# Normalising on GpSimd, output copies on ScalarE, fills on SyncE and row statistics ahead of their stage in an attention and mixture-of-experts kernel

## What was changed

The output that TensorE has turned is copied from PSUM by ScalarE (`take_out`); VectorE keeps only the reciprocal of the sums (`invert_sums`); GpSimd multiplies and adds (`normalise`), after every second piece of weights from the tenth on, and the units that are left when the pieces are done come behind them. The fills are issued by SyncE, one in each unit. SyncE loads the sum rows of the first three batches during the last two units, and VectorE takes their statistics there (`load_pre`, `stats_pre`). The gate weights are loaded, turned and split at the start of the program. In the feed-forward stage only the last four of 16 tiles have their statistics taken; the square roots are taken in two operations instead of four.

```diff
+            def wait_bank(engine, at):
+                if at < 2:
+                    return
+                if m_key[at - 2][0] == "max":
+                    engine.wait_ge(s_mfree, max_at[m_key[at - 2]])
+                else:
+                    engine.wait_ge(s_ofree, m_key[at - 2][1] + 1)
...
                     def store(u):
                         b, k = u // UN, u % UN
-                        sp.wait_ge(s_mfree, m_at["out", u] + 1)
+                        sp.wait_ge(s_ob, u + 1)
                         dst = sum_d[(b + 1) * S:(b + 2) * S, k * G * HD:(k + 1) * G * HD]
                         sp.dma_start(dst.rearrange("(t p) c -> p t c", p=P), ob[:, u % 2]).then_inc(s_store[u % 2], 16)
+
+                    def fill(f):
+                        e, c = divmod(f, 4)
+                        share = SHARE * P
+                        sp.dma_start(xs_d[N + e * share:N + (e + 1) * share, c * cq:(c + 1) * cq].rearrange("(t p) c -> p t c", p=P),
+                                     zrow[:, c // 3].unsqueeze(1).to_broadcast([P, SHARE, cq])).then_inc(s_fill, 16)
+
+                    def load_pre(first):
+                        if first == 0:
+                            sp.wait_ge(s_pv, ST * UN * (B - 1))
+                            for i in range(2):
+                                sp.wait_ge(s_store[i], 16 * (UN * (B - 1) // 2))
+                        for n in range(first, first + 3):
+                            if n >= 3:
+                                sp.wait_ge(s_bst2, n - 2)
+                            sp.dma_start(pre[:, n % 3], sum_d[S + n * P:S + (n + 1) * P, :]).then_inc(s_pre[n % 3], 16)
...
                             send_row(u + 1)
                         if u:
                             load_x(u)
+                        if u >= UNITS - 2:
+                            load_pre(6 * (u - UNITS + 2))
                         if u:
                             store(u - 1)
+                        if u >= UNITS - 2:
+                            load_pre(6 * (u - UNITS + 2) + 3)
+                        if u == 0:
+                            sp.wait_ge(s_zero, 3)
+                        if u < 4 * E:
+                            fill(u)
                     store(UNITS - 1)
+                    sp.wait_ge(s_fill, 16 * 4 * E)
...
-                    def normalise(u):
-                        at = m_at["out", u]
-                        dve.wait_ge(s_mready, at + 1)
-                        o = psM[:, at % 2, 0].rearrange("p (t g c) -> p t g c", t=ST, g=G)
-                        to = ob[:, u % 2].rearrange("p t (g d) -> p t g d", g=G)
-                        nc.vector.reciprocal(rec[:], o[:, :, :, HD]).then_inc(s_rec, 1)
-                        dve.wait_ge(s_rec, u + 1)
-                        nc.vector.tensor_tensor(o[:, :, :, 0:HD], o[:, :, :, 0:HD],
-                                                rec[:].unsqueeze(3).to_broadcast([P, ST, G, HD]),
-                                                ALU.mult).then_inc(s_scaled, 1)
-                        dve.wait_ge(s_scaled, u + 1)
-                        dve.wait_ge(s_x[u % 2], 16 * (u // 2 + 1))
-                        nc.vector.tensor_tensor(to, to, o[:, :, :, 0:HD], ALU.add).then_inc(s_mfree, 1)
+                    def invert_sums(u):
+                        dve.wait_ge(s_ofree, u + 1)
+                        if u:
+                            dve.wait_ge(s_scaled, u)
+                        nc.vector.reciprocal(rec[:], on[:, u % 2, :, :, HD]).then_inc(s_rec, 1)
...
+                        if u == 0:
+                            dve.wait_ge(s_gT2, 1)
+                            nc.vector.tensor_scalar_mul(gwf[:], psG, W_SCALE).then_inc(s_gwf, 1)
+                            dve.wait_ge(s_gwf, 1)
+                            nc.vector.tensor_copy(gwx[:, :, 0], gwf[:]).then_inc(s_gwh, 1)
+                            dve.wait_ge(s_gwh, 1)
+                            nc.vector.tensor_tensor(gwx[:, :, 1], gwf[:], gwx[:, :, 0], ALU.subtract).then_inc(s_gwx, 1)
+
+                    def stats_pre(first):
+                        for n in range(first, first + 3):
+                            dve.wait_ge(s_pre[n % 3], 16 * (n // 3 + 1))
+                            if n >= 4:
+                                dve.wait_ge(s_mv2, n - 3)
+                            nc.vector.bn_stats(bst[:, n % 4], pre[:, n % 3]).then_inc(s_bst2, 1)
+                        for n in range(first, first + 3):
+                            dve.wait_ge(s_bst2, n + 1)
+                            nc.vector.bn_aggr(mv2[:, n], bst[:, n % 4]).then_inc(s_mv2, 1)
+
                     for u in range(UNITS):
                         for t in range(ST):
                             for h in range(HALF):
                                 if u + 2 < UNITS:
                                     maximum(u + 2, t, h)
-                                if t == 2 and h == 0 and u:
-                                    normalise(u - 1)
-                    normalise(UNITS - 1)
+                                if t == 3 and h == 0 and u:
+                                    invert_sums(u - 1)
+                                if u >= UNITS - 2 and h == 0 and t % 3 == 0:
+                                    stats_pre(6 * (u - UNITS + 2) + t)
+                    invert_sums(UNITS - 1)
...
+                    def take_out(u):
+                        at = m_at["out", u]
+                        act.wait_ge(s_mready, at + 1)
+                        if u >= 2:
+                            act.wait_ge(s_ob, u - 1)
+                        o = psM[:, at % 2, 0].rearrange("p (t g c) -> p t g c", t=ST, g=G)
+                        nc.scalar.activation(on[:, u % 2], o[:, :, :, 0:VW], ACT.Copy).then_inc(s_ofree, 1)
...
+                            if t == 2 and u:
+                                take_out(u - 1)
                     copy_out(UNITS - 1)
+                    take_out(UNITS - 1)
...
+                    LEAD = 9
...
-                    def fill(f):
-                        e, c = divmod(f, 4)
-                        share = SHARE * P
-                        pool.dma_start(xs_d[N + e * share:N + (e + 1) * share, c * cq:(c + 1) * cq].rearrange("(t p) c -> p t c", p=P),
-                                       zrow[:, c // 3].unsqueeze(1).to_broadcast([P, SHARE, cq])).then_inc(s_zd, 16)
+                    def normalise(u):
+                        pool.wait_ge(s_rec, u + 1)
+                        o = on[:, u % 2, :, :, 0:HD]
+                        nc.gpsimd.tensor_tensor(o, o, rec[:].unsqueeze(3).to_broadcast([P, ST, G, HD]),
+                                                ALU.mult).then_inc(s_scaled, 1)
+                        pool.wait_ge(s_scaled, u + 1)
+                        pool.wait_ge(s_x[u % 2], 16 * (u // 2 + 1))
+                        to = ob[:, u % 2].rearrange("p t (g d) -> p t g d", g=G)
+                        nc.gpsimd.tensor_tensor(to, to, o, ALU.add).then_inc(s_ob, 1)
...
                         split(p)
                         if p + 2 < PIECES:
                             fetch(p + 2)
-                        if p % 2 == 0:
-                            fill(p // 2)
+                        if p >= LEAD and (p - LEAD) % 2 == 0:
+                            normalise((p - LEAD) // 2)
+                    for u in range((PIECES - 1 - LEAD) // 2 + 1, UNITS):
+                        normalise(u)
                     pool.wait_ge(s_wlo, PIECES)
...
-                    sp.dma_start(gw, gate_w).then_inc(s_gw, 16)
-                    for n in range(NT):
+                    for n in [0, *range(PRE, NT), *range(1, PRE)]:
                         sp.dma_start(xr[:, n, 0:D], row_of(n)).then_inc(s_row[n], 16)
...
                     act.wait_ge(s_cst, 1)
+                    deviation(0, PRE)
+                    high(0)
+                    deviation(PRE, NT)
                     act.wait_ge(s_zero, 1)
-                    deviation(0)
                     nc.scalar.activation(warm[:], eps[:], ACT.Silu)
                     for i in range(ST):
                         q = job_of[i]
-                        high(q)
+                        if i:
+                            high(q)
                         high(q + 1)
                         silu(i)
                         high(q + 2)
                         high(q + 3)
                         high_g(i)
-                        if i + 1 < ST:
-                            deviation(i + 1)
-                            nc.scalar.activation(warm[:], eps[:], ACT.Silu)
                     high(job_of[ST])
...
-                    stats(0)
-                    for n in range(1, ST):
+                    invert(0, PRE)
+                    norm(0)
+                    for n in range(PRE, NT):
                         stats(n)
-                        aggregate(n - 1)
-                    aggregate(ST - 1)
-                    dve.wait_ge(s_gT2, 1)
```

(123 more changed lines are left out.)

## The computation

```python
x = x + _L0_xattn_ref(_layernorm(x), ctx_512, ctx_512)   # x (4, 512, 512), ctx (4, 512, 128)
x = x + _L0_ffn_ref(_layernorm(x), gate_w, w1, w2, w3, sw1, sw2, sw3)

# attention: 32 query heads of 16, 8 key heads, each shared by 4 query heads; no mask
scores = einsum('bkgsd,bktd->bkgst', qh, kh) / sqrt(16)
out = einsum('bkgst,bktd->bkgsd', softmax(scores), vh)

# feed-forward: 8 experts of width 352, the best 2 for each of 2048 rows, and a shared one
scores = sigmoid(xt @ gate_w.T)
top_scores, top_idx = top_k(scores, 2)
top_scores = top_scores / (sum(top_scores) + 1e-20) * 2.5
y = einsum('eth,ehd->etd', silu(xt @ w1[e]) * (xt @ w3[e]), w2)
out = sum over the two experts of (score * y) + silu(xt @ sw1) * (xt @ sw3) @ sw2
```

## Where the time went without the edit

| | us |
|---|---|
| time, median of 3 runs (lowest, highest) | 853.89 (853.53, 854.14) |
| the profiled execution's own time | 854.67 |
| its span | 853.0 |
| TensorE matmuls busy, whole span | 737.2 |
| VectorE busy, whole span | 535.1 |
| ScalarE busy, whole span | 453.3 |
| GpSimd busy, whole span | 441.5 |
| from 170 to 250 us: TensorE, VectorE, ScalarE, GpSimd busy | 73.42, 73.74, 66.14, 71.75 |
| from 440 to 460 us: the same four | 10.83, 10.79, 7.48, 0.43 |

### Its profile

One profiled execution on the slowest core, in us unless ns is written; L12 is line 12 of the kernel. 1 busy time (PEld: TensorE's weight loads), 2 busy tenths in 40 slices (PEclk: granted clock), 3 DMA queues, 4 the chain that ended last, 5 costly groups with the idle time before them and its releaser, 6 DMA issues. The chain is left out here.

```text
span 853.0 us, 16255 instructions
## 1 busy us (share of the span) xinstructions
PE 737.2 (86%) x5776; PEld 358.7 (42%) x5776; DVE 535.1 (63%) x860; ACT 453.3 (53%) x864; POOL 441.5 (52%) x416
## 2 busy tenths in 40 slices
PE   2457999999999999999838698969999999999996
PEld 1321232222222232222215465635666666666663
DVE  8978999999999999999426666422223232232322
ACT  3533888888888888888833541212333233333331
POOL 5647999999899999989300004630222222222220
PEclk9999999999999999999977889988999999999999
DMA  7584454455545454453242104762354443444527
GB/s 246 156 238 133 134 148 139 139 140 139 137 134 153 130 148 141 128 147 102 62 136 112 38 25 169 261 216 50 75 96 79 82 94 76 89 85 79 97 38 246
DMA packets 84443, 107.40 MB, mean 126 GB/s; under 512 B 41880, under 2 KB 53720, under 8 KB 84304
## 3 DMA queue, kind: packets, MB, share of 16 engines
q1 hardware_dynamic: 66128, 56.35, 23.9%
q0 software_dynamic: 17664, 49.77, 22.1%
q10 hardware_dynamic: 576, 0.26, 0.1%
HBM read 60.45 MB, written 49.17 MB: 129 GB/s over the span
## 5 line engine op out<-in xcount | busy, mean ns | idle before, releaser
L406 DVE TENSOR_REDUCE nmax<-psM 128x2 f32<-128x1024 f32 x256 | 300.9, 1220 | 24.8 <-PE psM L297 24.5
L481 ACT ACTIVATE pr<-psS 128x512 f32<-128x512 f32 x512 | 276.2, 592 | 70.4 <-PE psS L320 67.9
L331 PE MATMUL psO<-pr,va 128*32 128x256 f32 x2048 | 165.1, 394 | 9.0 <-ACT ot L495 8.2
L802 POOL DMA_INDIRECT sum_scratch<-yo,num x39 | 60.7, 1557 | 206.6 <-ACT yo L982 190.0
L864 PE MATMUL psH<-W,xh 128*128 (+1 forms) x440 | 137.6, 320 | 3.5 <-issue 2.2
L864 PE MATMUL psU<-W,xh 128*128 (+1 forms) x440 | 137.6, 320 | 0.0
L297 PE MATMUL psM<-ks,qs 48*128 48x512 f16 x512 | 107.9, 402 | 28.3 <-DVE ob L420 20.1
L1044 DVE SCALAR_TENSOR_TENSOR gg<-psU,gg 128x352 f32<-128x352 f32 x55 | 28.8, 524 | 146.0 <-ACT gg L964 146.0
L964 ACT ACTIVATE gg<-psH 128x352 f32<-128x352 f32 x55 | 25.5, 464 | 169.0 <-PE psU L864 169.0
L320 PE MATMUL psS<-qs,ks 49*128 49x512 f16 x512 | 106.2, 389 | 0.0
L890 PE MATMUL psY<-W,gh 128*128 (+1 forms) x330 | 101.2, 389 | 4.1 <-ACT gh L970 2.4
(11 more groups left out here) (138 smaller groups left out, 890.4 us busy)
## 6 DMA issues: line engine op xcount, KB each, us to landing
wst<-in_L_ffn_w_dram POOLq DMA_DIRECT2D x32, 352.0 KB, 3.7
slots_in_scratch<-zrow POOLq DMA_DIRECT2D x32, 322.5 KB, 4.7
xt<-slots_in_scratch SPq DMA_DIRECT2D x39, 258.0 KB, 3.0
q_scratch<-W SPq DMA_DIRECT2D x24, 256.0 KB
qs<-q_scratch SPq DMA_DIRECT2D x64, 96.0 KB, 2.5
xr<-sum_scratch SPq DMA_DIRECT2D x19, 256.0 KB, 4.8
W<-in_x_dram SPq DMA_DIRECT2D x16, 256.0 KB, 8.3
ob<-in_x_dram SPq DMA_DIRECT2D x32, 128.0 KB, 2.8
```

The costliest lines, as they stand in the source:

```text
L331: last = nc.tensor.matmul(psO[32 * g:32 * g + 32, cols], va[:, u // UN * ST + t, k * VW:k * VW + 32], pr[:, t % 2, g, cols], start=(t == 0 ...
L406: nc.vector.tensor_reduce(to, psM[:, at % 2], AX.X, ALU.max, negate=True).then_inc(s_mfree, 1)
L481: nc.scalar.activation(pr[:, t % 2, g], psS[at % 3][:], ACT.Exp, scale=SCALE / Q_SCALE).then_inc(s_sfree, 1)
L802: nc.gpsimd.indirect_dma_start(out=sum_d, out_offset=bass.IndirectOffsetOnAxis(ap=num[:, r % 4].bitcast(U32), axis=0), in_=yo[:, (K_ROUTED ...
```

## Measured

Slower: a run takes 2.4% more time than it did.

The changed kernel takes 875.20 us (median of 4 runs, 871.25 to 876.35), the kernel before 854.01 us beside it. The ratio is 1.0241, 95% interval 1.0206 to 1.0276: 2.4% slower, about 21 us. The profiled execution is the shortest of the four, 871.25 us, with a span of 869.5 us against 853.0, so the trace can account for 16.5 us of the loss.

The account below looks back on a forecast made before the run. In attention, with four engines close to full, GpSimd's late normalising and then its pace were taken as the bound. +18 in attention, +4 at its end and -15 in the feed-forward stage gave +7, so 861 us, range 850 to 871.

Parts of the forecast that it names:

- The main cause: In attention: GpSimd ends unit 0 at about 124 us, the lag stays, and attention ends some 18 us later.
- the same pace as attention: In attention: GpSimd sets the pace at 11.2 us per unit, as slow as before; unit 26 normalised at about 415.
- The link: In attention: SyncE sends the row of unit u+2 behind the store of unit u-1, so unit 3 waits until about 130.
- The failed step: End of attention: the last reciprocal stands behind three preloaded statistics waiting for unit 30's store, and GpSimd is slower: +4 us.
- The gain of the feed-forward stage: Feed-forward stage: an earlier first up-projection, no waits for normalised rows and a higher clock, together -15 us.
- from the boundary to the first up-projection: Start of the feed-forward stage: with statistics ready, the first up-projection starts about 4 us sooner after the boundary.
- the 9.7 us of waits for normalised rows: Feed-forward stage: of TensorE's 16.7 us of waits for normalised rows, the 9.7 us not at the start go.
- 1 or 2: Feed-forward stage: fewer gaps may keep the clock up, for 1 or 2 us more gain.

## Looking back

### Why the prediction was right in direction and too small

The prediction said 861 us, 850 to 871, as a sum of +18 us in attention, +4 at its end and -15 in the feed-forward stage; measured were 875.20 us, against 854.01 before.

**The main cause, forecast and shown: GpSimd normalises too late, and the lateness stays.** GpSimd takes up unit 0 (the first of 32 pairs of batch and key head) only behind the tenth weight piece and ends it at 124.70 us (forecast: about 124), where VectorE had ended it at 95.23. TensorE stands for 24.0 us, and the last output is turned 19.8 us later than before (forecast: 18). With the normalising begun after the fifth piece, and nothing else changed, the kernel took 852.6 us, 0.9977 of the kernel before against 1.0241: by the ratios (0.0264 of 854 us) that one number carries 22.5 us, more than the whole loss. The prediction also said that GpSimd would then run at the same pace as attention, 11.2 us per unit. That was right: it ended unit 26 at 413.80 us, 11.1 us per unit from unit 0 on, against the 11.27 us per unit of attention before, so the lag shrinks only from 24.2 us to 19.8. Counted on TensorE, 14.2 of the 19.8 us are longer waits, and the rest is 5.7 us of longer busy time for as many matmuls, at a mean granted clock of 0.95 instead of 1.00. The prediction had no term for the clock here; how much of the 5.7 us a full clock would give back, with GpSimd setting the pace, no run shows.

**The link, forecast in part.** TensorE waits for a row of maxima that SyncE sends by DMA, and that row is queued on SyncE behind the store of a finished unit, which waits for GpSimd. The prediction named this link, and when the stores were issued one unit later the longest wait fell from 24.0 us to 17.0 and the kernel took 868.23 us. But TensorE still waited those 17.0 us, because VectorE's next reciprocal may not overwrite the only buffer of reciprocals before GpSimd has used it. The prediction did not see that second path; it did not change its sum. Between the store and the row SyncE also issues a fill and four loads (3.1 us); what they add to the wait was not tried.

**The failed step: the end of attention, sized at 4 us, measured 10.5.** The prediction put the last reciprocal of the sums, VectorE's part of the normalising, behind one group of three of the row statistics that are taken ahead for the feed-forward stage; that group waits for the store of unit 30. There are two such groups: the one ahead of it holds the reciprocal of unit 30, thereby the store of unit 30, and thereby the loads of the next group. The reciprocal of unit 31 came at 464.65 us with its sums ready at 455.11. With the two reciprocals put ahead of the statistics alone, the kernel took 867.49 us, 7.1 us less by the ratios. Perfetto Trace Analysis in the Trainium skill (section Tensor Engine Instruction (MATMUL, LD_WEIGHTS)) says that VectorE, ScalarE and GpSimd are strictly first in, first out; the trace agrees, with 9.5 us of a ready reciprocal behind work that nothing needed yet.

**Missing from the sum: 3.6 us at the boundary.** The feed-forward stage opened 6.06 us behind the last addition, 2.47 before. In all five traces of the changed kernel and its variants it was 6.05 or 6.06 us. It does not follow the landing of the last store: SyncE waited 1.6 us for that in the kernel before and in the changed one, and then 0.2 and 3.8 us for TensorE's sequencer; with the reciprocals ahead of the statistics it waited 3.4 us for the landing and 2.0 for the sequencer, and the boundary was the same 6.06 us. A late operation of GpSimd alone does not bring it about either: two such operations added to the kernel before, a constant and an addition, left its time as it was (1.0005 in both runs). The cause is open.

**The gain of the feed-forward stage: forecast 15 us, about right.** In the two profiled executions it is 17.3 us: 3.6 from the boundary to the first up-projection (forecast: 4) and 13.7 from there to the end, where the 9.7 us of waits for normalised rows are gone, as forecast, and 4 us more. The 4 us are not firm. From the first up-projection to the end, the five traces of the changed kernel and its variants took 388.4 to 392.2 us, and those of the kernel before and of the two runs with a late GpSimd operation 400.4 to 402.9. Their means are 12.0 us apart, 2.3 us more than the waits, where the prediction had 1 or 2. The means of the way from the boundary to the first up-projection are 3.1 us apart. The granted clock in the first 30 us behind the first up-projection was 0.91 to 0.95 in the changed versions and 0.78 to 0.81 in the others; in the next 30 us the two overlap (0.90 to 1.00 against 0.89 to 0.93).

With the terms of the two profiled executions the sum is 19.8 + 10.5 + 3.6 - 3.6 - 13.7 = 16.5 us, the difference of their spans. The medians differ by 21.2 us. An estimate that takes, for each stage, the mean of the traces with the same work there (two to five) comes to 21.1 + 10.5 + 3.6 - 3.1 - 12.0 = 20.1 us. So the profiled execution of the changed kernel, the shortest of four, may have been short in attention and in the feed-forward stage; no trace of a longer one shows it. With both causes mended, the normalising from the fifth piece and the reciprocals ahead of the statistics, the kernel took 846.34 us, 0.9913 of the kernel before (0.9883 to 0.9942).

### What to carry to other kernels

When work moves to an engine that runs through a list of its own, look up the time at which that list reaches it, and follow what waits for it, through every queue that is worked in order. Here a store that waited for GpSimd held the row that TensorE needed (24.0 us), and with that out of the way the single buffer of reciprocals held VectorE and so TensorE (17.0 us). If the pace on both sides is nearly equal, most of a late start is kept to the end: 24.2 us of lag became 19.8. Filler work put on an idle engine belongs behind the short operations that others wait for, and a chain of loads, work and stores between two engines has to be counted link by link.

### What was not expected of the hardware

The 3.6 us at the boundary: 6.05 to 6.06 us between the last addition and the first operation of the next stage in five traces of changed versions, whatever their time, against 2.47 us in the kernel before, and 2.46 and 2.47 with a late operation of GpSimd added to it.

The granted clock behind short stops: in the changed kernel it was 0.50 from 224 to 228 us, with TensorE busy throughout, after a wait of 2.21 us for a row that ended at 221.34. With the normalising begun after the fifth piece, a wait of 1.94 us that ended at 141.12 left it at 1.00.
